# The last two attention layers of a six-layer model: one pipeline of 32 tiles, one step per link

**Profile.** The page is one execution under the profiler, slowest core; times in us unless marked ns, Lnnn a source line. Parts: engine busy times, 40 slices in busy tenths (PEclk is TensorE's granted clock), DMA queues, the critical chain, the costliest instruction groups (busy, mean ns, idle before and its releaser), DMA issues.

```text
span 1369.0 us, 28927 instructions
## 1 busy us (share of the span) xinstructions
PE 1167.6 (85%) x10760; PEld 970.5 (71%) x10760; DVE 651.5 (48%) x1621; ACT 384.8 (28%) x1026; POOL 295.4 (22%) x348
## 2 busy tenths in 40 slices
PE   4998669997999999999778898777878279999976
PEld 3776445657999999999646565565656269999974
DVE  3777753472222222222368886655555733233224
ACT  2444331122222222222123332111212124444421
POOL 2112431302222222222111111111111023333310
PEclk9999888998999999999889999998888679999999
DMA  4322332004350155202545551111011053414315
GB/s 164 79 63 55 95 87 91 23 10 164 106 177 32 36 196 163 105 32 82 180 176 199 170 176 38 26 29 32 26 34 32 12 182 101 147 51 130 118 59 154
DMA packets 88899, 131.15 MB, mean 96 GB/s; under 512 B 44992, under 2 KB 72640, under 8 KB 83904
## 3 DMA queue, kind: packets, MB, share of 16 engines
q1 hardware_dynamic: 77248, 101.00, 23.8%
q0 software_dynamic: 8640, 23.60, 5.0%
q10 hardware_dynamic: 2880, 4.75, 1.0%
HBM read 103.37 MB, written 25.95 MB: 94 GB/s over the span
## 4 chain that ended last, share of the span: by engine, by line
PE 68%; DVE 14%; DMA 7%; issue 5%; ACT 3%; POOL 2%; SPq 1%; ACTq 0%; DVEq 0%; POOLq 0%
PE bank L1493 27%; PE bank L1502 13%; PE bank L1222 9%; DVE KB L893 6%; PE bank L1215 5%; DMA MEM<-in_ctx_rows,row 3%; PE bank L1229 2%; PE bank L1415 2%; PE bank L1430 2%; PE bank L1421 2%; PE bank L1247 2%; PE bank L1361 2%; POOL QK L534 1%; DMA GY<-y_rows 1%; DMA RT<-xn_rows,idx_from 1%
## 5 line engine op out<-in xcount | busy, mean ns | idle before, releaser
L1493 PE MATMUL bank<-XT,W 128*128 128x128 f32 x3312 | 387.2, 277 | 0.0
L1493 PEld LDWEIGHTS bank<-XT,W 128*128 128x128 f32 x3312 | 380.6, 194 | 0.1
L1158 DVE SCALAR_TENSOR_TENSOR HB<-bank,W,GS 128x128 f32<-128x128 f32 x414 | 126.2, 347 | 281.2 <-PE bank L1493 281.2
L1502 PE MATMUL bank<-W,HB 128*128 128x256 f32 x828 | 192.0, 379 | 0.0
L694 ACT ACTIVATE GS<-bank,W 128x128 f32<-128x128 f32 x414 | 129.2, 363 | 195.6 <-PE bank L1493 195.6
L555 POOL DMA_INDIRECT y_rows<-YS,idx_to x82 | 83.1, 1013 | 400.9 <-DVE YS L1166 396.9
L1502 PEld LDWEIGHTS bank<-W,HB 128*128 128x128 f32 x828 | 151.2, 190 | 17.2
L604 ACT COPY XT<-bank 128x256 f32<-128x256 f32 x146 | 54.5, 373 | 279.3 <-PE bank L1215 279.1
L893 DVE TENSOR_TENSOR KB<-QK,cst 128x1024 f32<-128x1024 f32 (+1 forms) x96 | 96.2, 1043 | 50.5 <-POOL QK L534 28.7
L547 POOL DMA_INDIRECT RT<-xn_rows,idx_from x82 | 79.7, 972 | 109.5 <-DVE idx_from L1065 80.9
L1166 DVE TENSOR_TENSOR YS<-bank,b 128x256 f32<-128x256 f32 x82 | 34.8, 425 | 141.5 <-PE bank L1502 141.5
(11 more groups left out here) (180 smaller groups left out, 1594.3 us busy)
## 6 DMA issues: line engine op xcount, KB each, us to landing
W<-in_W SPq DMA_DIRECT2D x12, 1542.0 KB, 6.7
CXT<-in_ctxT SPq DMA_DIRECT2D x16, 1028.0 KB, 5.6
W<-in_W SPq DMA_DIRECT2D x9, 1028.0 KB, 5.0
W<-in_W SPq DMA_DIRECT2D x12, 768.0 KB, 6.4
v_rows<-VS SPq DMA_DIRECT2D x64, 136.0 KB, 1.7
VB<-v_rows SPq DMA_DIRECT2D x256, 34.0 KB, 2.0
GY<-y_rows SPq DMA_DIRECT2D x32, 256.0 KB, 2.9
W<-in_W SPq DMA_DIRECT2D x9, 512.0 KB, 4.9
```

The source lines that it names most:

```text
L1158: last = nc.vector.scalar_tensor_tensor(out=HB[:, u, 2 * r + i, :], in0=bank[3 + par][:, i * P:(i + 1) * P], scalar=bias, in1=GS[:, par, i ...
L1493: last = mm(bank[bk][:, i * P:(i + 1) * P], W1[:, u, col:col + P], XT[:, u, c, :], start=(c == 0), stop=(c == 1))
L1502: last = mm(dst, HB[:, 1 - u, j, :], W2[:, 1 - u, j * D:(j + 1) * D], start=(j == 0), stop=(j == 2 * R - 1))
```

**Old kernel.**

- time, median of 3 launches: 1379.98 us (1374.47 to 1382.54)
- time of the profiled execution: 1370.75 us
- its span: 1369.0 us
- TensorE busy: 1167.6 us (85%)
- VectorE busy: 651.5 us (48%)
- ScalarE busy: 384.8 us (28%)
- GpSimd busy: 295.4 us (22%)

**Computes.**

```python
x = x + _L0_xattn_ref(_layernorm(x), ctx_1024, ctx_1024, ...)   # layer 0
x = x + _L0_attn_ref(_layernorm(x), ...)                        # layer 1
x = x + _L0_ffn_ref(_layernorm(x), ...)                         # experts
x = x + _L1_xattn_ref(_layernorm(x), ctx_1024, ...)             # layer 2 of the attention layers
x = x + _L1_attn_ref(_layernorm(x), ...)                        # layer 3 of the attention layers
x = x + _L1_ffn_ref(_layernorm(x), ...)                         # experts
...
def _L1_xattn_ref(q, kv, Wq, Wkv, Wc):
    qp = einsum('bld,ed->ble', q, Wq)
    scores = einsum('bld,bmd->blm', qp, kv)
    idx = argmax(scores, axis=-1)
    mem = take_along_axis(kv, idx[..., None], axis=1)
    mk, mv = split(einsum('bld,ed->ble', mem, Wkv), 2, axis=-1)   # one K and one V for all 16 heads
    attn = softmax(einsum('bhld,bmd->bhlm', heads(qp), mk) * scale)
    return einsum('bhlm,bmd->bhld', attn, mv) -> rows @ Wc.T
...
def _L1_attn_ref(x, Wq, Wk, Wv, Wo):
    q, k, v = heads(x @ Wq), heads(x @ Wk), heads(x @ Wv)          # 16 heads of 16 features
    q, k = _rope(q), _rope(k)
    return softmax(causal(q k^T * scale)) v -> rows @ Wo
```

**Modification.** Layers 2 and 3 of the attention layers leave the shared `attention_step` and become `gather_layer` and `rotary_layer`, which `late_pair` runs in one sequence of steps; in ten steps both have tiles in work. Each link of a tile's chain now stands in another step, up to ten steps deep. In layer 2, K and V are projected once for all heads: 128 columns for K, 16 for V, and K is masked once (128 x 512) rather than twice (128 x 1024). In layer 3, query and key are made with tokens on partitions, in one matmul of 512 columns for each half of the features; VectorE rotates them there, GpSimd adds, and four transposes bring them to features on partitions. Half of the K spread there is done by VectorE, half by four ScalarE activations. The scores of both layers use half the partitions for each matmul, as layers 0 and 1 do. V goes through a ring of eight buffers in memory. In the list of output stores, the loads go ahead of the stores.

```diff
+    ang = (p % T).astype(np.float32)[:, None] * inv[None, :]
+    cos, sin = np.repeat(np.cos(ang), 2, axis=1).astype(np.float32), np.sin(ang).astype(np.float32)
+    sin = np.concatenate([-sin, sin], axis=1)
...
+        def late_pair(third, fourth):
+
+            for st in range(-2, NT + 10 + NT):
+                if st < NT + 8:
+                    third(st)
+                if st >= NT - 2:
+                    fourth(st - NT)
+
+        def done(eng, name, k, t):
+
+            need(eng, s[name], n_before(name, k) + t + 1)
+
+        def done_dma(eng, name, k, t):
+
+            need(eng, s[name][t % 2], (n_before(name, k) // 2 + t // 2 + 1) * PER[name])
 
...
+            def rotary_layer(st):
+                if live(st):
...
+                if live(st - 2):
+                    done(act, "qt_sb", 3, st - 2)
+                    done(act, "sc_ps", 3, st - 4)
+                    for h in range(HC // 2):
+                        last = nc.scalar.activation(KB[:, st % 2, 1, h, :], QK[:, st % 2, 3, :], ACT.Copy,
+                                                    scale=const("quad_mask")[:, h:h + 1])
+                    last.then_inc(s["kb1"], 1)
...
-                elif k == 2:
-                    order = (softmax_less_max, normalise_stats, residual, attention_out, normalise, spread_k, look_up)
-                else:
-                    order = (softmax_less_max, normalise_stats, normalise, rotate, router_last, residual, router_next, spread_k, attention_out)
...
+            def softmax(k, t):
+                done(dve, "sc_ps", k, t)
+                sc = score_halves.rearrange("p r (h t) -> p r h t", t=T)
+                top = mx[:].rearrange("p (r h) -> p r h", r=2)
+                nc.vector.tensor_reduce(top, sc, AX.X, ALU.max).then_inc(s["mx"], 1)
+                done(dve, "mx", k, t)
+                done(dve, "pt_ps", k, t - 2)
+                nc.vector.tensor_tensor(PR[:, t % 2, :].rearrange("p (r h t) -> p r h t", r=2, t=T), sc,
+                                        top.unsqueeze(3).to_broadcast([P, 2, HC, T]), ALU.subtract).then_inc(s["sub"], 1)
...
+            def mask_k(k, t, src):
+                done(dve, "sc_ps", k, t - 2)
+                nc.vector.tensor_tensor(KB[:, t % 2, 0, 0:HC // 2, :], src.unsqueeze(1).to_broadcast([P, HC // 2, P]),
+                                        const("quad_mask").unsqueeze(2).to_broadcast([P, HC // 2, P]), ALU.mult).then_inc(s["kb"], 1)
+
+            def gather_layer(st):
+                if live(st - 1):
+                    t = st - 1
+                    done(dve, "cs_ps", 2, t)
+                    nc.vector.max(top8[:], bank[2][:, 0:S]).then_inc(s["top"], 1)
+                    done(dve, "top", 2, t)
+                    nc.vector.max_index(idx8[:], top8[:], bank[2][:, 0:S]).then_inc(s["idx"], 1)
+                    done(dve, "idx", 2, t)
+                    done_dma(dve, "mem", 2, t - 2)
+                    nc.vector.tensor_tensor(row[:, t % 2:t % 2 + 1], idx8[:, 0:1], const("row0")[:, t:t + 1], ALU.add).then_inc(s["row"], 1)
+                if live(st - 4):
+                    softmax(2, st - 4)
+                if live(st - 3):
+                    done(dve, "k_sb", 2, st - 3)
+                    mask_k(2, st - 3, KT[:, (st - 3) % 2, :])
+                if live(st + 1):
+                    done(dve, "xt_ps", 2, st - 1)
+                    norm_apply(s, n_before("stat", 2), st + 1, (st + 1) % 2)
+                if live(st - 6):
+                    heads_out(2, st - 6)
+                if live(st - 7):
+                    residual_late(2, st - 7)
+                if live(st + 2):
+                    combine(st + 2)
+                    norm_stats(s, n_before("stat", 2), st + 2, st % 2)
+
+            def rotary_layer(st):
+                if live(st - 1):
+                    done(dve, "qk_ps", 3, st - 1)
+                    done(dve, "qk_sb", 3, st - 2)
+                    q = bank[1][:].rearrange("p (g d) -> p g d", d=HD)
+                    nc.vector.tensor_tensor(RT[:, 0, :].rearrange("p (g d) -> p g d", d=HD), q,
+                                            const("cos").unsqueeze(1).to_broadcast([P, 2 * H, HD]), ALU.mult)
+                    pairs = bank[1][:].rearrange("p (g i j) -> p g i j", i=HD // 2, j=2)
+                    turned = RT[:, 1, :].rearrange("p (g i j) -> p g i j", i=HD // 2, j=2)
+                    for j in range(2):
+                        last = nc.vector.tensor_tensor(
+                            turned[:, :, :, j], pairs[:, :, :, 1 - j],
+                            const("sin")[:, j * HD // 2:(j + 1) * HD // 2].unsqueeze(1).to_broadcast([P, 2 * H, HD // 2]), ALU.mult)
+                    last.then_inc(s["rope"], 1)
+                if live(st - 4):
+                    softmax(3, st - 4)
+                if live(st + 1):
+                    done(dve, "xt_ps", 3, st - 1)
+                    norm_apply(s, n_before("stat", 3), st + 1, (st + 1) % 2)
+                if live(st - 6):
+                    heads_out(3, st - 6)
+                if live(st - 2):
+                    done(dve, "qt_sb", 3, st - 2)
+                    mask_k(3, st - 2, QK[:, st % 2, 2, :])
+                if live(st - 7):
+                    residual_late(3, st - 7)
+                if live(st + 2):
+                    done(dve, "res", 2, st + 2)
+                    norm_stats(s, n_before("stat", 3), st + 2, st % 2)
+                if live(st - 8):
+                    router_stats(1, st - 8)
+                if live(st - 9):
+                    router_norm(1, st - 9)
 
             def pick(vals, rank, c, E, m_out):
...
             def scores(k, u, c):
-                if k < 2:
-                    if c == 0:
-                        for r in range(2):
-                            mm(bank34[:, r, 0:256], ident_bf[:], causal_bf[:, 0:256], start=True, stop=False, skip_group_check=True)
-                    for b in range(BT):
-                        for r in range(2):
-                            rows = slice(64 * r, 64 * r + 64)
-                            last = mm(bank34[32 * b:32 * b + 32, r, c * P:(c + 1) * P], QK[rows, u, c, 32 * b:32 * b + 32],
-                                      KB[rows, u, c, 0:HC // 2, 32 * b:32 * b + 32], start=False, stop=True, skip_group_check=True)
-                    return last
-                masked = k != 2
-                if masked and c == 0:
-                    mm(bank[4], ident_bf[:], causal_bf[:], start=True, stop=False, skip_group_check=True)
+                if k != 2 and c == 0:
+                    for r in range(2):
+                        mm(bank34[:, r, 0:256], ident_bf[:], causal_bf[:, 0:256], start=True, stop=False, skip_group_check=True)
                 for b in range(BT):
-                    last = mm(bank[4][32 * b:32 * b + 32, c * HC * T:(c + 1) * HC * T], QK[:, u, c, 32 * b:32 * b + 32],
-                              KB[:, u, c, :, 32 * b:32 * b + 32], start=not masked, stop=True, skip_group_check=True)
+                    for r in range(2):
+                        rows = slice(64 * r, 64 * r + 64)
+                        q = QRING[rows, u, c, 32 * b:32 * b + 32] if k == 2 else QK[rows, u, c, 32 * b:32 * b + 32]
+                        last = mm(bank34[32 * b:32 * b + 32, r, c * P:(c + 1) * P], q,
+                                  KB[rows, u % 2, 0 if k == 2 else c, 0:HC // 2, 32 * b:32 * b + 32], start=k == 2, stop=True,
+                                  skip_group_check=True)
...
+            def score_late(k, t):
+                done(pe, "kb", k, t)
...
+            def gather_layer(st):
+                if st == -2:
+                    pe.wait_ge(s_load[1], 16 * len(late_names))
+                if live(st - 7):
...
+                    done(pe, "res", 2, st - 8)
+                    project_out_late(2, st - 7)
+                if live(st - 2):
+                    done(pe, "mt_sb", 2, st - 2)
+                    done(pe, "o_sb", 2, st - 6)
+                    done(pe, "v_sb", 2, st - 3)
+                    for c in range(C2):
+                        mm(bank[6][:, DV:DV + P], W["Wk2"][:, c, :], CT[:, st % 2, c, :], start=(c == 0), stop=(c == C2 - 1))
+                    project_rows(bank[6][:, DV + P:DV + P + HD], W["Wv2"], CT[:, st % 2, :, :], HD).then_inc(s["kv_ps"], 1)
+                if live(st - 3):
+                    score_late(2, st - 3)
+                if live(st - 5):
+                    done(pe, "v_sb", 2, min(st - 2, NT - 1))
+                    weigh_late(2, st - 5)
+                if live(st):
+                    done(pe, "q_sb", 2, st)
+                    done_dma(pe, "cxt", 2, st)
+                    done(pe, "idx", 2, st - 1)
+                    for c in range(C2):
+                        for b in range(BT):
+                            last = mm(bank[2][32 * b:32 * b + 32, 0:S], QRING[:, st % 4, c, 32 * b:32 * b + 32],
```

(146 more changed lines are left out.)

304 lines of the change are left out of this document (165 added, 139 removed).

**Estimate beforehand.** Layer 3 was to be bound by TensorE's work, layer 2 by a ring of waits between VectorE and TensorE. 1380 - 70 - 9 + 5 = 1306 us; it predicted 1304 us, range 1272 to 1340 us.

**Outcome.** New time over old: 0.9028, so faster.

The changed kernel takes 1244.2 us (median of 4 launches, 1243.25 to 1244.72) against 1377.62 us before: a ratio of 0.9028 with a 95% interval of 0.8996 to 0.9059. It is faster by 133 us, and the forecast was 1304 us with a range of 1272 to 1340 us. The profiled execution has a span of 1242.1 us; the span before was 1369.0 us.

The account below looks back on a forecast made before the run.

Parts of the forecast that it names:

- 70 us saved in layer 3: Layer 3: 15 tiles at 8.7 us each instead of 13.4 us save about 70 us.
- 9 us saved in layer 2: Layer 2: a tile falls to 8.8 us, which saves 9 us over 16 tiles.
- 5 us more for the drain: End of the two layers: ten steps of drain cost about 5 us more than the old tail.
- Layer 3 loses its serial chain: Layer 3: links stand in different steps, so the 13.4 us chain goes and the busier engine, TensorE, sets the pace.
- 8.7 us a tile is left: Layer 3: TensorE's 10.7 us per tile, with projections corrected and four transposes added, becomes 8.7 us.
- 9.3 and 8.2 us: Layer 3: TensorE's remaining work per tile, some 9.3 us at the low clock and 8.2 at the full one.
- A ring remains in layer 2: Layer 2: look-up waits for context scores, VectorE works, then TensorE may write the bank and works; 8.8 us a tile.
- VectorE's part: Layer 2's ring: look-up, softmax, mask, normalisation and head output take some 4.7 us.
- TensorE's part: Layer 2's ring: 4 us of TensorE work follow once VectorE lets it write the bank.
- The slower end: Layers 2 and 3: four engines lock one another, 32 steps of 12.5 us or more, 1395 us; chance of slower 0.04.

**Why the prediction was right in its direction and wrong in its size.**

**The main cause.** The kernel became 133 us faster because TensorE no longer waits for round trips within a step, and has less to do. In layer 3 a tile fell from 13.4 to 7.25 us in the later tiles (7.39 on average), which there is TensorE's own work without a gap. With the projection, rotation, add and transposes of a tile put back in one step, and no work added, the kernel took 1289.19 us instead of 1244.2, 45 us more. With the old number of streamed columns put back instead, it took 1286.82 us, 43 us more. With both, and with layer 2's gather in the step behind its look-up, it took 1433.7 us, above the 1377.62 us of before; layer 3 alone then took 201.4 us from its first to its last projection, as long as in the kernel before (201.6), against 110.9 us in the changed kernel. In layer 2 a tile fell from 9.42 to 7.42 us, since the gather got a step of its own and VectorE and TensorE have less to do in the ring of waits that sets its step: with the gather back in the step behind its look-up the kernel took 1328.63 us, with two more masks in that ring 1272.83. How much each of these gave in layer 2 is not settled.

**Where the sum was off.** The forecast added up 70 us saved in layer 3, 9 us saved in layer 2 and 5 us more for the drain, 1306 us in all, and stated 1304. In the two traces layer 3 saves 90.7 us, layer 2 44.2 us, the output loop, which the sum left out, 11.1 us, and the drain costs 16.8 us. The largest miss is the ring of layer 2, the next the tile of layer 3.

**"Layer 3 loses its serial chain" was right.** The prediction said that the chain of projection, rotation, add, K spread and scores goes from 13.4 us a tile to what the busiest engine needs. The trace shows that for the later tiles: TensorE is busy 29.01 of 29.01 us over four of them. Among the earlier ones ScalarE's part of the K spread still holds TensorE up.

**"8.7 us a tile is left" was wrong; it is 7.25 us.** The sum took TensorE's busy time of before, 10.7 us, and corrected it for the projections alone (3.85 us out, 2.5 in). Two terms failed. First, the scores were left as they were, though the diff changed them. In the chain before, a causal matmul and 16 records of scores stand in a tile of layer 3, at the lower clock; the same 16 records stand in an early tile of layer 2 at a granted clock of 1.00:

```profile
1011.89 0.61 PE bank L1245
1012.50 1.87 PE bank L1247 x16
708.40 1.00 PE bank L1247 x16
```

In the changed kernel a tile has 0.33 us of causal matmuls and 32 records of scores of 0.60 us, 1.55 us less. Part of that is the clock: in the kernel with the old order, columns and gather the new ones took 0.54 and 1.04 us at a granted clock of 0.50, so the form alone is worth 0.90 us at the lower clock, and 0.40 us for the scores at the full one. Each matmul uses half the partitions now. The trace agrees in direction, 0.60 us for the 32 records against 1.00 us for the 16 records of the old form, both at a granted clock of 1.00. Second, a middle was taken between the lower clock and the full one, 9.3 and 8.2 us. The granted clock was 1.00 over the whole stage after, so the full one was right. (The 8.2 does not follow from the 0.85 that the prediction names, by which it would be 7.9; it follows from 0.88, the granted clock over the whole stage before.) With the scores counted and the full clock, the sum would have been 7.4 to 7.8 us, an estimate from these numbers: 9.3 - 0.90 = 8.4 at the old clock, times 0.88, or 8.2 - 0.40. That is beside 7.25 measured; what is left is not assigned. The saving over the 15 tiles between first and last projection was 91 us, not 70.

**"A ring remains in layer 2" was right; its 8.8 us were 7.42.** The ring is as it was described: look-up, softmax, mask, normalisation and head output on VectorE, then TensorE's K and V, scores, weighing and context scores. Two masks of 0.69 us put into it cost 28.6 us; the same two masks behind it cost nothing that can be measured (1244.51 us). VectorE's part was put at 4.7 us and is 4.2 (764.03 to 768.24); TensorE's part was put at 4 us and is 3.2, of which the context scores are 0.87. The prediction does not say from which pieces its 4 us were added; in an early tile of the stage before, at a granted clock of 0.50, the context scores alone take 1.87 us. Of such small terms the gain of layer 2 is made: 2.0 us a tile instead of 0.6, so 32 us over 16 tiles instead of 9. One step of 9.4 us fell away besides: by the code the first projection of layer 3 stands 16 steps behind the first query projection of layer 2, not 17. The prediction did not count that step. The stage as a whole became 44.2 us shorter, some 3 us more than these two.

**The drain cost 17 us, not 5.** From the last projection of layer 3 to the first expert transpose it takes 78.7 us instead of 61.9, since a tile now goes through ten steps, each with an exchange between engines. The steps become short, 2.0 to 4.8 us from one output or router projection to the next at the end, but there are more of them than the old kernel had.

**Not in the sum: the output loop.** The prediction did not speak of the loads that the diff put ahead of the stores. The last part of the kernel, experts and output, became 11.1 us shorter, and all of it in the last stretch: 42.0 us from 1200 us on, against 53.0 us from 1316 us on. Before, each load of 2.7 us stood behind a store that waited for a result. This is read from the two traces; no run undid it alone.

**The slower end did not come.** The forecast named steps of 12.5 us in which the engines lock one another. The changed kernel is far from it. With the gather one step closer, a tile of layer 2 did take up to 14.0 us, by the gather in the ring and not by engines that lock one another, and the kernel, at 1328.63 us, was still faster than before.

**What stays open.** How the 44 us of layer 2 divide between the room for the gather, the shared K and V and the single K mask is not settled. The run that took the room away had a gather of 5.4 us, which the kernel before did not have (3.0 us); so it made more than it undid. Two runs price the other two: with two masks more in the ring VectorE masks for 2.0 us a tile, near the 2.36 us of before, and layer 2 takes 28 us more; with the old number of columns it takes 16 us more. Those two alone come to 44 us, with nothing left for the room, though taking the room away costs time too; so the shares cannot be had by adding such runs. What the new scores and the K spread on ScalarE are worth in layer 3 was not tried by itself.

**What to carry to other kernels.**

Go through a pipelined step engine by engine and look for the ring: the last work of one step that the first work of the next waits for. Work added in the ring cost its full time and more here; the same work behind it was free, as the two masks show. Where TensorE is the busiest engine, price its work from pieces at the clock that the new schedule will hold, and go through the diff for every matmul whose shape changes. When a step is given more depth, count the drain, and when links are pulled apart, give the longest round trip, here a gather, a whole step.

**What the runs showed of the hardware.**

- **More waiting came with a lower clock in one place and not in another.** With 1.4 us of VectorE work added in the ring of layer 2, TensorE's waits rose from 1.0 to 2.0 us a tile, the granted clock fell from 1.00 to 0.83, and the same 16 matmul records took 1.71 us instead of 0.87, about the ratio of the two levels, 2.4 and 1.2 GHz. A tile took 2.5 us more for 1.4 us of work. The Trainium skill's page "TensorE: Matmul & The Clock Gate", section "Part 1: The HAM clock gate", says that the lower clock is the default and that activity releases it; this run agrees in direction. But with layer 3's links put back in one step, 2.8 us of wait in each step of 10.2 us left the granted clock at 1.00 over four tiles, so the waiting time alone does not tell it.
- **A gather beside a large load is slower.** The gather of 128 rows took 3.0 us (median, 2.7 to 3.2) before, when the load of 1 MB of context had ended ahead of it (load issued at 776.95 and 5.4 us long, gather in the chain at 783.32). After, the look-up comes sooner, the gather is issued 1.5 us behind the load (764.09 and 765.54), and takes 5.3 us (median, 2.8 to 7.0). The same kernel can show both: with the gather back in the ring it took 4.6 to 5.7 us beside a context load, and 2.76 and 2.77 us for the last two tiles, when no context load was left. The Trainium skill's page "DMA: Bandwidth & Descriptors", section "Issuing engines are not separate DMA queues", says that transfers from different engines run on the same 16 DMA engines and interleave; the trace agrees in so far as a gather issued by GpSimd is slower beside a load that SyncE issued. In the changed kernel this costs little in the steady tiles, as the gather has a step of room.
